# Attention steps with the sum piece ahead of the energies on TensorE

### What is the reference?

```
x: (16, 256, 2048)   ctx: (16, 256, 512)
u = layernorm(x)
q = Wq u;  k = Wk ctx;  v = Wv ctx
energy    = q^T k / 16                        # (2048, 512) for each batch
attention = softmax(energy)
x = x + tanh(g_xattn) * (Wskip u + v attention^T)
x = x + tanh(g_ffn) * (layernorm(x) W^T + bias + lora(layernorm(x)))
```

### What was edited?

Up to the last three steps, TensorE issues the sum piece of a step ahead of its energies; in the last three steps it is issued behind them, as before. No other engine's program changes.

```diff
                 for g in range(NG):
                     b, m = divmod(g, STEPS)
+                    if g >= LAG and g < NG - LAG:
+                        sum_piece(g - LAG)
                     energy(g)
                     if g == 2:
                         pe.wait_ge(s_wtl, 3)
                         for k in (2, 3):
                             pe.wait_ge(s_gv, k - 1)
                             g_or_v(0, k)
-                    if g >= LAG:
+                    if g >= NG - LAG:
                         sum_piece(g - LAG)
```

### What does the profiler show before the change?

One profiled execution on the slowest core, in us unless ns is written; L12 is line 12 of the kernel. 1 busy time (PEld: TensorE's weight loads), 2 busy tenths in 40 slices (PEclk: granted clock), 3 DMA queues, 4 the chain that ended last, 5 costly groups with the idle time before them and its releaser, 6 DMA issues.

```text
span 2203.9 us, 28474 instructions
## 1 busy us (share of the span) xinstructions
PE 2173.1 (99%) x10208; PEld 1013.5 (46%) x10208; DVE 1522.2 (69%) x2705; ACT 902.8 (41%) x1589; POOL 972.0 (44%) x715
## 2 busy tenths in 40 slices
PE   5999999999999999999999999999999999999999
PEld 2444444444444444454444444444544444444444
DVE  6888888888888888885545455554575656565653
ACT  5677767677767767662111111111341111111110
POOL 1112222222122222165444444454587767777776
PEclk8999999999999999999999999999999999999999
DMA  6677778887877777777777676767758767676763
GB/s 177 152 178 177 174 178 189 182 176 177 183 182 179 177 170 171 173 200 222 181 206 193 194 199 194 204 187 201 215 156 236 178 209 184 206 193 199 193 195 101
DMA packets 625100, 409.77 MB, mean 186 GB/s; under 512 B 524864, under 2 KB 542272, under 8 KB 624832
## 3 DMA queue, kind: packets, MB, share of 16 engines
q1 hardware_dynamic: 620352, 391.18, 69.8%
q10 hardware_dynamic: 4608, 16.78, 2.9%
HBM read 181.41 MB, written 100.66 MB: 128 GB/s over the span
## 4 chain that ended last, share of the span: by engine, by line
PE 92%; DVE 2%; issue 2%; ACT 2%; DMA 1%; POOL 0%; SPq 0%; ACTq 0%; POOLq 0%; DVEq 0%
PE ps_s L950 21%; PE ps_e L950 14%; PE ps_e L1492 10%; PE ps_e L1493 10%; PE ps_e L1494 10%; PE ps_g L1494 5%; PE ps_g L1493 5%; PE ps_g L1492 5%; PE ps_g L950 4%; PE ps_s L1493 3%; PE ps_s L1492 3%; PE ps_s L1494 3%; DVE uc L438 1%; ACT wc L1331 1%; POOL ul L567 0%
## 5 line engine op out<-in xcount | busy, mean ns | idle before, releaser
L1268 POOL TENSOR_TENSOR xr<-xr,run 128x512 f32<-128x512 f32 x256 | 354.5, 1395 | 307.4 <-DVE run L1426 232.4
L567 POOL TENSOR_TENSOR ul<-u,uh 128x512 f16<-128x512 f32 x128 | 158.9, 1246 | 615.5 <-ACT uh L632 509.3
L1492 PE MATMUL ps_e<-wc,uc 128*128 128x512 f16 x1024 | 388.1, 379 | 0.9 <-issue 0.6
L1494 PE MATMUL ps_e<-wc,uc 128*128 128x512 f16 x1024 | 388.1, 379 | 0.0
L1493 PE MATMUL ps_e<-wc,uc 128*128 128x512 f16 x1024 | 388.1, 379 | 0.0
L1364 ACT ACTIVATE un<-u32n 128x512 f16<-128x512 f32 x192 | 115.4, 626 | 506.1 <-DVE u32n L456 214.9
L950 PE MATMUL ps_s<-pt,vh 128*128 128x512 f16 x1024 | 305.8, 380 | 4.5 <-DMA pt<-pn 4.5
L461 DVE TENSOR_TENSOR un<-u32n,un 128x512 f16<-128x512 f32 x192 | 245.1, 1294 | 39.4 <-ACT un L1364 34.7
L651 ACT ACTIVATE pf<-ps_e,nbias,e_scale 128x512 f32<-128x512 f32 x256 | 198.5, 776 | 135.0 <-DVE nbias L792 134.9
L1440 DVE SCALAR_TENSOR_TENSOR xr<-ps_e,a_ffn,xr 128x512 f32<-128x512 f32 x64 | 48.0, 751 | 277.5 <-PE ps_e L1494 265.9
L809 DVE SCALAR_TENSOR_TENSOR pn<-pf,rinv,pn 128x512 f16<-128x512 f32 x256 | 180.9, 748 | 59.6 <-ACT pn L661 55.6
(11 more groups left out here) (156 smaller groups left out, 3635.7 us busy)
## 6 DMA issues: line engine op xcount, KB each, us to landing
xb<-in_x SPq DMA_DIRECT2D x64, 512.0 KB, 5.4
x_scratch<-xb SPq DMA_DIRECT2D x64, 512.0 KB, 4.4
u32n<-x_scratch SPq DMA_DIRECT2D x32, 1024.0 KB, 7.1
xr<-x_scratch SPq DMA_DIRECT2D x64, 512.0 KB, 6.7
acc_scratch<-xr SPq DMA_DIRECT2D x64, 512.0 KB, 5.0
xr<-acc_scratch SPq DMA_DIRECT2D x64, 512.0 KB, 7.0
out<-xr SPq DMA_DIRECT2D x63, 512.0 KB, 4.6
wscan<-in_L_ffn_W ACTq DMA_DIRECT2D x32, 512.0 KB, 4.0
```

The lines of the kernel that those rows point to most:

```text
L567: nc.gpsimd.tensor_tensor(ul[:, ct, cols], u32[:, ct, :], uh[:, ct, cols], ALU.subtract).then_inc(s_ul, 1)
L1268: nc.gpsimd.tensor_tensor(o, o, run[:, h, :], ALU.add).then_inc(s_add, 1)
L1492: nc.tensor.matmul(bank[:, :], hi, wh, start=k == 0, stop=False)
L1494: ins = nc.tensor.matmul(bank[:, :], lo, wh, start=False, stop=k == HK - 1)
```

### How long did it take before?

| | before |
|---|---|
| time, median of 3 runs | 2207.41 us (2205.47 to 2208.37) |
| profiled execution | 2205.88 us, span 2203.9 us |
| PE busy | 2173.1 us (99%) |
| DVE busy | 1522.2 us (69%) |
| ACT busy | 902.8 us (41%) |
| POOL busy | 972.0 us (44%) |
| stretch from 100 to 1000 us: PE, DVE, ACT busy | 896.52, 781.78, 629.03 us of 900 us |
| granted PE clock in that stretch | 1.00 |

### What was predicted before the run?

TensorE was taken to bound the attention stage; a step becomes 6.47 + 2.05 = 8.5 us, and 125 steps times 1.4 us add 175 us. Forecast 2383 us, 8 times in 10 between 2345 and 2425 us.

### Did it help?

The kernel now needs 7.0% more time.

The changed kernel takes 2361.99 us (median of 5 runs, 2358.59 to 2362.39) where the kernel before takes 2207.41 us. The ratio is 1.0701, with a 95% interval from 1.0689 to 1.0712: 7.0% slower.

What follows compares the result with a forecast made beforehand.

Steps and rivals of the forecast that it cites:

- The cause: Attention stage: sum_piece(n) directly behind the energies waits for VectorE's addition of piece n-2, behind both row maxima; slower 0.96.
- The size of the wait: TensorE ahead of each sum piece: 2.05 us idle a step, of which 1.58 us are VectorE's row maximum, bias and addition.
- hand-over and refilling: TensorE around the wait: counted with the last matmul's tail on top of VectorE's 1.58 us, to make 2.05 us a step.
- The tail itself: Last energy matmul before the wait: 0.38 us long against a pitch of 0.215, counted in the 2.05 us.
- The G and V products: TensorE, about 60 of the 128 steps: products of 1.30 us hide in the wait, leaving a step of 8.5 us.
- The transposed weights: Second path, row maxima to piece: weights land about 10.3 us behind the last energy matmul, needed at 12.1; only late landings cost.
- VectorE's load: VectorE's own step in the attention stage: some 6.6 us and up to 2 us of extras, just fitting in 8.5 us.
- The other side: VectorE's addition is a step further ahead than read, so PE never waits: 2207 us; within 0.2% had 0.03.

### Why was the prediction right, and the one term that was too large?

The prediction was 2383 us, between 2345 and 2425; the kernel took 2361.99 us.

**The cause.** The prediction said that TensorE, once the sum piece stands directly behind the energies of the step before, must wait for VectorE to add the piece that holds its PSUM bank, and that this addition stands behind both row maxima of those energies. That is the main cause of the 155 us that the changed kernel lost. In the trace TensorE is idle 123.9 us ahead of the first matmuls of sum pieces, in 120 waits, each ended by that addition; before the change the instructions of sum pieces waited for it 0.2 us, once. With the addition moved ahead of the row maxima the kernel took 2302.65 us and these waits fell to 3.7 us; with a statistics operation of 0.60 us moved ahead of the addition, a step of the chain became longer by just 0.60 us and the kernel took 2480.02 us, of which 52 us are TensorE running at a lower granted clock. Under the order before, the same move of the addition left the time at 2204.19 us against 2206.05, within the error.

**The size of the wait.** The prediction took 2.05 us for each step: 1.58 us on VectorE, and 0.47 us for the tail of the last matmul, the hand-over and the refilling of the array. The trace has 1.86 us: 1.60 us on VectorE, 0.20 us from where the next matmul could have started to the start of the row maximum (0.165 us of tail and 0.04 us of hand-over), and 0.06 us from the end of the addition to the first matmul of the piece, whose weight load starts 0.05 us behind that end. So hand-over and refilling were the mis-sized part: 0.10 us where the prediction had 0.47 - 0.165, about 0.3 us, and no run shows refilling as a time of its own. 0.19 us in 125 steps are 24 us, and 2383 - 24 = 2359 us is the measured time within 3 us; in the trace the attention stage grew by 154.6 us, 1.24 us a step, where the prediction had 1.4. The tail itself was rightly in the sum: the energy matmuls are 0.38 us long and start 0.215 us apart, and the row maximum starts 0.42 us behind the start of the last. The Trainium skill, "TensorE: Matmul & The Clock Gate", section "Single matmul latency", gives (398 + N) / 2.4 ns for a single bf16 matmul at full clock, 379 ns for N = 512; the trace agrees for float16, with a median of 379 ns. The profile models where a matmul ends; what was measured apart from that is the 0.42 us.

**The G and V products.** The prediction let them hide in the wait. They do: the chain of work goes from the energies to VectorE also in the steps that have one, and such a step is 8.34 us long, against the predicted 8.5.

**The transposed weights.** The prediction said that the path from the row maxima over the scaled weights and the DMA to the matmuls that read them had room (10.3 us against 12.1), and would cost only with late landings. In the changed kernel that held: from 60 us on TensorE waits 4.2 us for them, in 6 waits, and in one step read from the trace they need 10.0 us (last energy matmul at 544.55, transposition issued at 550.26, 4.3 us to land) where TensorE comes to them after 11.7 us (next sum piece at 554.97, and its six skip matmuls). But the room is there only because the other wait stretches the step to 8.3 us. Once the addition was moved out of the way, TensorE came to the weights 7.98 us behind its last energy matmul, where they need 9.25 us at the least (5.05 us on VectorE and ScalarE and 4.2 us of DMA), and had 14.45 us before the change. Of the 155 us the kernel then kept 97. That the weights' path sets this rest, and not VectorE's load, was shown by one operation of 0.6 us added to each step of VectorE in two places: on the path to the weights the kernel took 2335.27 us, behind that path 2307.66 us, against 2302.65 us without it. So the change opens two waits that lie beside each other, and the longer one sets the time. How much longer it is, the 58 us overstate, because the moved addition also left the path to the weights: that path was 4.63 us from the second row maximum to the issue of the transposition, where the changed kernel has 5.29. With the operation of 0.6 us in its place the kernel took 127.5 us more than before. By these runs the weights alone would cost about 97 us with the shorter path and, as an estimate, about 127 us with the path as the changed kernel has it. When I wrote what I expected of the kernel with the addition moved, I put it at 2240 us, 63 us too low, since I took the average 14.4 us of a pair of steps for what TensorE needs in each. Pairs without G or V products need 12.9 us: they wait 1.3 to 3.0 us each, 56 of the 71 us of waits for the weights, and some of the pairs that do have products wait too. In that kernel's trace, 103 us longer than the one before, the waits are 75 us and the growth of TensorE's busy time 22 us, of which an estimated 14 us go with the lower granted clock (0.98) behind the waits.

**VectorE's load.** The prediction let VectorE's step just fit into 8.5 us. It did fit: the row maxima waited 171.2 us for the energies, against 22.3 us before.

**The other side.** The prediction named, as the way to no slowdown, that the addition could stand a step further ahead than read. It does not: 120 of the sum pieces waited for it.

### What carries over to other kernels?

When work is reordered on the busiest engine, list for each moved piece every wait that it performs, and find in the other engine's program which operation raises the semaphore and what stands ahead of it there; the slack is the work between the two, and an order that puts a consumer directly behind the producer of something else can turn a free wait into a loop between two engines. Then shorten the loop that shows, but expect the next one right behind it: here taking the whole first wait away returned 58 of 155 us, and part of that came from shortening the second. An addition that frees a buffer is best put ahead of the reductions that need fresh results, but it pays only where somebody waits for it.

### What did the runs show of the hardware that was not expected?

- TensorE's granted clock fell in kernels whose waits were only a little longer. With a wait of at most 1.7 us in each step it stayed at 1.00 in the stretch from 60 to 1100 us (2.4 GHz). With the 0.60 us operation ahead of the addition, and so with waits of up to 2.3 us, it was 0.95 in the same stretch: in some steps matmuls behind the wait run at the lower level, 1.2 GHz, and last 0.63 instead of 0.38 us, while a neighbouring step with the same wait of 2.29 us and the same matmuls runs at full clock. This cost 52 us of TensorE's busy time in a run that by its longer steps alone would have lost 68 us. The length of one wait does not decide it. In the kernel with the addition moved ahead, twelve matmuls took 4.41 us behind a wait of 2.59 us, and one batch later 2.75 us, at a granted clock of 1.00, behind a longer wait of 2.91 us (chain of work: start us, length us, what):
```profile
557.04 2.59 issue
559.63 4.41 PE ps_s L950 x12
...
620.52 2.91 issue
623.43 2.75 PE ps_s L950 x12
```
What decides it was not measured.

The Trainium skill, "Perfetto Trace Analysis", section "Matmul Optimizations", says that the matmul engine scales its power with its use, so that matmuls should run back to back in batches; the trace agrees in direction, with the clock of 1.00 and 0.95 and the 0.63 us above, while the wait of 2.91 us shows that a gap need not cost clock.
- A wait on TensorE costs little beyond itself at full clock: the weight load starts 0.05 us and the matmul 0.06 us behind the end of the operation waited for. Ahead of the wait the last matmul runs out, 0.165 us more than it costs back to back.
- A DMA transposition of the same size took 4.2 us to land in the fastest case and 4.3 to 4.6 us in the median, but up to 8.5 us in the kernel with the addition moved ahead; one that ended a wait of 2.59 us there took 5.9 us. Why these took longer was not looked into.
